# The first layer's rounded activation written by ScalarE, and two exponential blocks and one product tile issued later

### What does this kernel compute?

```python
def hypergraph_conv(x, adj, W, b):
    H = (adj != 0).astype(x.dtype)
    w = adj.reshape(N, -1)[:, :C]
    xw = jnp.einsum('ncd,hd->nch', x, W)
    Dn = 1 / einsum('nce,ne->nc', H, w);  Be = 1 / H.sum(axis=1)
    m = Be[:, :, None] * jnp.einsum('nce,nch->neh', H, xw)
    return Dn[:, :, None] * jnp.einsum('nce,neh->nch', H, m) + b
...
h = layer_norm(relu(hypergraph_conv(x, adj, W1, b1)), gamma, beta)   # 512 x 512 a sample
X = _layernorm(x + hypergraph_conv(h, adj, W2, b2) + x)              # 512 x 256 a sample
Xw = X @ Wv + bv
e = leaky_relu(sj[:, None, :] + si[:, :, None] + ab[0])
alpha = adj * exp(e);  transition = alpha / (alpha.sum(-1) + 1e-12)
H = sum over k = 0, 1, 2 of (transition^k X) @ Wk[k] + bk[k]
return _layernorm(X + relu(H))
```

### What was edited?

ScalarE reads each tile of the first layer from PSUM twice: once for the rounded activation and once for the unrounded one; VectorE no longer makes the rounded copy. On ScalarE the first layer comes between the second and the third exponential block, and on VectorE the rest of the split comes between the second and the third choice of the larger exponential. TensorE issues the last tile of the product of X behind the second layer's product and the sums of squares, and the second layer's product waits for all four unrounded tiles at its start.

```diff
@@ ScalarE: hidden(s)
                 wait(eng, hid_lo_ready, 4 * s)
+                wait(eng, w2_psum, 4 * s)
                 for t in range(HT):
                     eng.wait_ge(hid_psum, 4 * s + t + 1)
+                    eng.activation(hid_hi[:, t, :], ps[:, W1_BANKS[t], :], ACT.Relu,
+                                   bias=b1_col[:, t:t + 1]).then_inc(hid_hi_ready, 1)
                     eng.activation(hid[:, t, :], ps[:, W1_BANKS[t], :], ACT.Relu,
                                    bias=b1_col[:, t:t + 1]).then_inc(hid_ready, 1)
@@ ScalarE: body
-                for j in range(NT):
-                    exponentials(r, j)
+                exponentials(r, 0)
+                exponentials(r, 1)
                 if first_layer:
                     hidden(s)
+                exponentials(r, 2)
+                exponentials(r, 3)
+                if first_layer:
                     squares(s, (0, 1))
                 split_attention(r, 0)
@@ VectorE
-            def split_hidden(s):
-                wait(eng, w2_psum, 4 * s)
+            def hidden_low(s):
                 for t in range(HT):
+                    eng.wait_ge(hid_hi_ready, 4 * s + t + 1)
                     eng.wait_ge(hid_ready, 4 * s + t + 1)
-                    eng.tensor_copy(hid_hi[:, t, :], hid[:, t, :]).then_inc(hid_hi_ready, 1)
-                    eng.wait_ge(hid_hi_ready, 4 * s + t + 1)
                     low(hid_lo[:, t, :], hid[:, t, :], hid_hi[:, t, :], hid_lo_ready)
@@ VectorE: body (layer0 calls hidden_low(0) in place of split_hidden(0))
-                for j in range(1, NT):
-                    larger_exponential(r, j)
-                if first_layer:
-                    split_hidden(s)
+                larger_exponential(r, 1)
+                if first_layer:
+                    hidden_low(s)
+                larger_exponential(r, 2)
+                larger_exponential(r, 3)
                 attention_low(r, 0)
@@ TensorE: hidden_product(s)
-                            [(h, hid_hi_ready, 4 * s + h + 1) for h in range(HT)]
+                            [(0, hid_ready, 4 * s + HT)] + [(h, hid_hi_ready, 4 * s + h + 1) for h in range(HT)]
@@ TensorE: body
                 z10_product(r, 0)
                 if first_layer:
                     hidden(s)
-                for t in range(1, NT):
-                    z10_product(r, t)
+                z10_product(r, 1)
+                z10_product(r, 2)
                 if first_layer:
                     hidden_product(s)
                     sum_squares(s)
+                z10_product(r, 3)
                 first_hop(r)
```

More of the change, by code:

```diff
@@ L955, in layer0 @@
                 split_w2()
-                split_hidden(0)
+                hidden_low(0)
                 constant_dots()
```

### Where does the old version spend its time?

One profiled execution on the slowest core, in us unless ns is written; L12 is line 12 of the kernel. 1 busy time (PEld: TensorE's weight loads), 2 busy tenths in 40 slices (PEclk: granted clock), 3 DMA queues, 4 the chain that ended last, 5 costly groups with the idle time before them and its releaser, 6 DMA issues.

```text
span 958.2 us, 17613 instructions
## 1 busy us (share of the span) xinstructions
PE 879.8 (92%) x6240; PEld 825.2 (86%) x6240; DVE 761.8 (80%) x1736; ACT 460.6 (48%) x984; POOL 312.9 (33%) x267
## 2 busy tenths in 40 slices
PE   6789998989999899998999899998999989999975
PEld 5677997979889797998979799897979989797965
DVE  5776788887888888887888877888888788888674
ACT  3327336372653637365363735536364553736341
POOL 2315125241422524142252404325241332424131
PEclk9899899999999999999999999999999999999997
DMA  9010011102011110201111020111102011100001
GB/s 258 0 45 23 1 45 45 46 17 73 0 44 44 44 44 0 88 0 44 44 44 44 0 88 0 44 44 44 44 0 88 0 44 44 44 1 1 23 1 44
DMA packets 29816, 36.90 MB, mean 39 GB/s; under 512 B 2656, under 2 KB 21216, under 8 KB 29792
## 3 DMA queue, kind: packets, MB, share of 16 engines
q1 hardware_dynamic: 27936, 34.48, 11.5%
q10 hardware_dynamic: 1856, 2.10, 0.6%
HBM read 28.19 MB, written 8.39 MB: 38 GB/s over the span
## 4 chain that ended last, share of the span: by engine, by line
PE 66%; DVE 16%; issue 10%; ACT 7%; DMA 1%; POOL 0%; ACTq 0%; DVEq 0%; POOLq 0%
PE ps L1068 59%; DVE hid_hi L804 5%; DVE hid_lo L669 3%; PE ps L1081 3%; ACT expo_slope L550 2%; DVE expo L888 2%; ACT turn_hi L563 2%; PE ps L1165 1%; PE ps L1140 1%; ACT expo L548 1%; ACT z_hi L536 1%; DMA adj_sb<-in_adj_dram 1%; DVE att_lo L669 0%; DVE bias_j_slope L879 0%; POOL rstd L441 0%
## 5 line engine op out<-in xcount | busy, mean ns | idle before, releaser
L422 POOL TENSOR_TENSOR expo<-expo,adjT 128x512 f32<-128x512 f32 x64 | 96.9, 1534 | 183.0 <-DVE expo L888 183.0
L505 ACT ACTIVATE edge_hi<-ps,Be 128x256 fp32r<-128x256 f32 x128 | 51.8, 472 | 159.5 <-DVE Be L767 148.1
L441 POOL TENSOR_TENSOR rstd<-var_eps,minus_half 128x4 f32<-128x4 f32 x16 | 23.7, 1484 | 257.8 <-DVE var_eps L844 257.8
L1068 PE MATMUL ps<-w_hi,hid_hi 128*128 128x258 f32 x256 | 63.1, 347 | 41.4 <-DVE hid_hi L804 41.2
L1068 PEld LDWEIGHTS ps<-w_hi,hid_hi 128*128 128x128 f32 x256 | 48.1, 238 | 53.9 <-DVE hid_hi L804 52.5
L669 DVE TENSOR_TENSOR hid_lo<-hid,hid_hi 128x512 fp32r<-128x512 f32 x64 | 88.7, 1386 | 2.2
L1068 PE MATMUL ps<-edge_hi,incT 128*128 128x256 f32 (+1 forms) x512 | 86.6, 291 | 2.3 <-DVE edge_lo L770 1.8
L1068 PE MATMUL ps<-node_hi,inc 128*128 128x256 f32 (+1 forms) x512 | 83.4, 284 | 1.2 <-ACT node_hi L593 1.2
L1068 PE MATMUL ps<-edge_lo,incT 128*128 128x256 f32 x512 | 82.7, 283 | 0.0
L1068 PE MATMUL ps<-node_lo,inc 128*128 128x256 f32 x512 | 81.8, 281 | 0.0
L1068 PEld LDWEIGHTS ps<-edge_hi,incT 128*128 128x128 f32 x512 | 71.3, 193 | 3.5 <-issue 2.0
(11 more groups left out here) (146 smaller groups left out, 2317.7 us busy)
## 6 DMA issues: line engine op xcount, KB each, us to landing
adj_sb<-in_adj_dram SPq DMA_DIRECT2D x16, 1024.0 KB, 5.3
x_sb<-in_x_dram SPq DMA_DIRECT2D x16, 512.0 KB, 4.1
out_dram<-out_sb SPq DMA_DIRECT2D x16, 512.0 KB, 3.2
adjT<-in_L_gnn_W_dram ACTq DMA_DIRECT2D x2, 512.0 KB, 8.2
X_pair<-in_L_gnn_Wk_dram ACTq DMA_DIRECT2D x1, 768.0 KB, 11.0
z<-in_L_gnn_Wv_dram ACTq DMA_DIRECT2D x1, 256.0 KB, 11.6
z<-in_L_gnn_aw_dram SPq DMA_DIRECT2D x1, 256.0 KB, 6.2
z<-in_L_gnn_bk_dram SPq DMA_DIRECT2D x2, 128.0 KB, 7.3
```

What stands on the lines that cost most here:

```text
L422: eng.tensor_tensor(expo[:, j, :], expo[:, j, :], adjT[:, r % 2, j, :], ALU.mult).then_inc(att_ready, 1)
L441: eng.tensor_tensor(rstd0[:, :], var_eps0[:, :], minus_half[:, :], ALU.pow).then_inc(rstd0_ready, 1)
L505: eng.activation(edge_hi[:, t, 0:D], src, ACT.Copy, scale=Be[:, t:t + 1]).then_inc(edge_hi_ready, 1)
L1068: last = eng.matmul(dst[:, 0:width], stationary, moving, start=(n == 0), stop=(n == len(terms) - 1))
```

### How fast was the old version?

| | before |
|---|---|
| time, median of 3 | 959.97 us (958.78 to 961.05) |
| span of the profiled execution | 958.2 us |
| TensorE busy (matmul) | 879.8 us, 92% |
| VectorE busy | 761.8 us, 80% |
| ScalarE busy | 460.6 us, 48% |
| GpSimd busy | 312.9 us, 33% |

### What was expected?

TensorE was taken to set the pace, newly waiting for GpSimd's sums. A loss of 0.4 us per body, about 1.7 us with the clock loss, times fifteen bodies gave 25 us more: 985 us, range 962 to 1002.

### What happened to the run time?

Change in run time: +4.3%.

The changed kernel took 1001.79 us (median; 1001.53 to 1002.97), against 960.51 us for the kernel before in the same comparison: 1.0434 times as long, 95% interval 1.0415 to 1.0453, or some 41 us more. An increase was forecast too, but of 25 us.

The account below looks back on a forecast made before the run.

Parts of the forecast that it names:

- the clock: TensorE behind its new, longer wait for the sums: lower granted clock loses the old wait's 1.4 us per body.
- removing the old wait alone gives back about 4 us per body: TensorE's hidden product no longer waits for the rounded activation; alone this returns some 4 us per body.
- GpSimd's sums would come about 3 us later: Late exponential blocks delay GpSimd's multiplications; sums of squares end near 497.9 instead of 494.86, TensorE waiting about 5 us.
- the row sums start about 0.9 us earlier and one tile of 1.3 us then follows them: On TensorE, row sums of squares gain 0.9 us, the held six-matmul tile adds 1.3 us: 0.4 us lost per body.
- The count of fifteen bodies: Fifteen bodies have the changed stage, each losing about 1.7 us: 25 us in all.
- The way to the other side: GpSimd, less disturbed by VectorE, ends its chain 2.5 us earlier; each body gains 0.8 us: 948 us; chance of faster 0.18.

### Why was the prediction right about the direction and too small in size?

The forecast was 985 us (962 to 1002), 25 us more than before; the kernel took 1001.8 us, 41 us more. The main cause, shown: the two exponential blocks issued late hold up GpSimd, which multiplies all four blocks before it adds the squares, and TensorE waits for these sums. In the changed kernel that wait is 78.1 us in all, where before there was none. With the blocks alone put back to their old place it fell to 2.8 us, and the time from 1001.8 to 928.0 us. With nothing but 1.67 us of GpSimd's other work moved behind the sums, the kernel took 979.0 us. With these pieces put back one by one and together, the blocks cost 73 us and the product tile issued behind the sums 26 us; ScalarE's writes gained 58 us. The forecast had this mechanism right and its size too small, because of one term, the clock.

**That removing the old wait alone gives back about 4 us per body was nearly right.** (A body is one turn of the loop over the samples; fifteen have the changed stage.) With ScalarE writing the rounded activation and both orders left as they were, the kernel took 902.2 us, 58 us less than before. From the first body's scores to the last's 52 us were gained, 3.5 us in each of fifteen bodies; another 7.6 us came from the prologue, which the forecast did not have. The 41.2 us of waiting for the rounded activation were gone in every kernel with these writes; with the tile alone left late, 25.9 us of waiting for the unrounded one stood in their place.

**That GpSimd's sums would come about 3 us later was right.** It was reckoned, in the times of the trace before, that the multiplication of the late third block starts near 487.8 us and the sums end near 497.9 us. In the changed kernel the same body runs 15.5 us later; with that taken off the two were at 488.0 and 498.3 us. The sums had ended at 494.86 us before. TensorE was to wait about 5 us; it waited 5.26 us in that body.

**That the row sums start about 0.9 us earlier and one tile of 1.3 us then follows them was right on average.** Counted from the start of the body's attention scores on TensorE, the row sums start 21.4 us later in both of two neighbouring bodies, against 21.9 and 22.8 us before: 0.5 and 1.4 us earlier. The tile's six matmuls take 1.4 us at full speed.

**The term that failed is the clock.** The prediction took the loss after the new, longer wait as the old one's 1.4 us, which made 1.7 us per body (1.8 us with the rounded 0.4 us). The old loss was read correctly: 2.8 us at 1.2 GHz behind the wait. But behind the 5.26 us wait the granted clock was 0.50 for 7.2 us in one body and, behind a wait of 5.25 us, for 5.3 us in the next. Half of that is lost: an estimate of 3.6 and 2.65 us, 3.1 us on average instead of 1.4 us. All of it lies on the path, since TensorE is busy from there to the next body's scores. The terms (row sums earlier, tile, clock) then add up to -0.5 + 1.4 + 3.6 = 4.5 us for one body and -1.4 + 1.4 + 2.65 = 2.65 us for the other. The two bodies grew from 55.9 to 60.2 and from 56.8 to 59.2 us, 4.3 and 2.4 us. From the third body on the bodies of both kernels alternate between these two lengths, all but the last of the fifteen.

The Trainium skill, in "TensorE: Matmul & The Clock Gate", section "HAM oscillation — how this bites in real kernels", describes a loop in which each wait puts the next burst of matmuls on the throttled clock, at a cost of half the throttled time. The trace agrees with that: in both bodies the burst behind the wait ran at 0.50.

The test of this term was to add work. With four product tiles computed for nothing between the second layer's product and the row sums, the granted clock stayed at 1.00, the row sums started as late as in the changed kernel, and the kernel took 963.5 us: 38 of the 41 us came back, 2.7 us in each of the thirteen bodies from the third on, close to the 3.1 us of the estimate, and nothing but the clock had changed for the better in these. With three unused tiles about 1.1 us of waiting was left in each body; behind it the clock still fell in ten of fourteen bodies, which in the steady state were 1.4 us longer than the others, and the kernel took 977.5 us; that this much filling would be enough had been expected and was wrong.

**The count of fifteen bodies was too simple.** The prologue, in which ScalarE also writes the rounded activation, was not in the sum: the scores of the first body start at 77.00 us instead of 81.42 us. By the third body this gain was used up (194.61 against 194.87 us), and thirteen bodies then lose some 43 us. Fifteen times 3.3 us would have been 49 us.

**The way to the other side did not come about.** It had GpSimd end its chain 2.5 us earlier because VectorE disturbs it less. The third and fourth multiplication took 1.29 and 1.60 us instead of 1.57 us each, the sums 2.94 instead of 2.97 us. With 42 us less work on VectorE these instructions of GpSimd became shorter by tenths of a microsecond at most.

### What carries over to other kernels?

When an order of work is changed to feed one wait, follow what is put back in that order through every engine that consumes it: here two blocks moved behind the first layer were needed by a third engine, whose next task was an input of the very stage that was to gain. Price a wait of TensorE together with the stretch at the lower clock behind it, taken from the trace for a wait of that length, and not from that of a shorter one; where the trace has none, the term gets a range. Where several reorderings ride on one good step, measure the step by itself first: alone it gave 58 us, and the two reorderings together took 99.6 us.

### What did the runs show of the hardware that had not been expected?

The time for which the clock stays low is not fixed by the wait: behind two waits of 5.26 and 5.25 us the granted clock stayed at 0.50 for 7.2 and 5.3 us, while TensorE was busy. Why these differ was not tried. A short wait can be enough, and need not be: with three unused tiles in each body, waits of 1.1 us were followed by the lower level in ten bodies and by full speed in four, and the four were 1.4 us shorter. What decides this was not tried.

Useless matmuls in a wait can pay: 24 of them in each body made the changed kernel 38 us shorter.
